# Products by C shared between VectorE and GpSimd in an eight-slot pattern, and a first group with all its z ahead of its first scan

### Which function is being tuned?

```python
xn = x * rsqrt(mean(x * x) + EPS) * norm_w          # norm_w is folded into in_proj_w
x_inner, z = split(xn @ in_proj_w.T, 2)             # 1024 channels each
xc = silu(causal_conv4(x_inner) + conv_b)           # u
x_ssm = xc @ x_proj_w.T                             # B (16), C (16), dt (1) of each token
dt = softplus(x_ssm[..., -1:] * dt_w + dt_b)
h_t = exp(dt_t * A) * h_(t-1) + (dt_t * u_t) * B_t  # 16 states per channel
y_t = sum_n(h_t * C_t) + D_param * u_t
out = (y * silu(z)) @ out_proj_w.T + residual
```

### Which lines change?

GpSimd multiplies the slots with slot % 8 in (1, 4, 6) by C, three of eight in place of two of eight. `SUMS` gives TensorE's order of sums within a group: in each eight slots it is 0, 2, 1, 3, 5, 4, 7, 6, and the waits on `ns_done` follow that order. In the first group all four z projections are made ahead of the first scan, two of them through parts of `psA` that are free then (`zbank`); the second half of its dt stays in its slots. The scaling of the input projection by norm_w goes from GpSimd (four operations at the end of the attention) to ScalarE (two ahead of the last unit's `ointT_out`, two behind it).

```diff
@@ -264,11 +264,6 @@
             for k in range(EC):
                 ins = pool.tensor_scalar(w["diag"][:, k, :], w["half"][:], skip[:, k:k + 1], None, ALU.mult)
             ins.then_inc(w["tables_made"], 1)
-            pool.wait_ge(w["win_in"], 16)
-            for k in range(DC):
-                ins = pool.tensor_scalar(w["win"][:, k, :], w["win"][:, k, :], w["vec"][:, k:k + 1], None, ALU.mult)
-            ins.then_inc(w["win_scaled"], 1)
-
         @block.vector
         def _(dve):
             ch = Chain(dve, dchain)
@@ -522,7 +517,17 @@
                 for p in range(2):
                     unit(2 * i + 1 + p, 1 - p)
             unit(U - 1, 1, after=False)
+
+            def scale_win(k):
+                act.activation(w["win"][:, k, :], w["win"][:, k, :], ACT.Copy, scale=w["vec"][:, k:k + 1]).then_inc(w["win_scaled"], 1)
+
+            act.wait_ge(w["in"], 64)
+            act.wait_ge(w["win_in"], 16)
+            scale_win(0)
+            scale_win(1)
             ointT_out(U - 1)
+            scale_win(2)
+            scale_win(3)
 
         @block.tensor
         def _(pe):
@@ -707,7 +712,6 @@
 XSLOT = [3, 7, 11, 15]
 ZSLOT = [19, 23, 26, 29]
 OFFSET = 6
-ZFIRST = [19, 21, SLOTS, SLOTS + 2]
 TSLOT = [1, 2]
 CSLOT = [8, 10]
 PSLOT = [18, 19]
@@ -717,8 +721,11 @@
 DSLOT = [[22, 23, 24, 25], [27, 28, 30, 31]]
 SSLOT = [27, SLOTS + 1]
 LEAD = 2
-POOLQ = 1
+POOLED = [s for s in range(SLOTS) if s % 8 in (1, 4, 6)]
+KEPT = [s for s in range(SLOTS) if s not in POOLED]
 BEHIND = 4
+SUMS = [[4 * (s // 4) + r for r in ([0], [], [2], [1, 3], [], [1], [0], [3, 2])[s % 8]] for s in range(SLOTS)]
+SUMMED = [r for late in SUMS for r in late]
 EARLY = 4
 PARTS = [0, 2, EARLY, EC]
 DUSLOT = [0, 4, 12]
@@ -786,12 +793,19 @@
     sp.dma_start(w["vec"][:], io["vec"]).then_inc(w["in"], 16)
 
 
-ORDER = [n + 1 - (n >= POOLQ) for n in range(NQ)]
-
-
-def products(g, s):
-
-    return 3 * EC * g + 3 * (s // 4) + ORDER[s % 4]
+def count(slots, g, s):
+
+    return len(slots) * g + sum(1 for r in slots if r <= s)
+
+
+def last_of(slots, q):
+
+    return max((s for s in slots if s % 4 == q), default=None)
+
+
+def first_of(slots, q):
+
+    return min((s for s in slots if s % 4 == q), default=None)
 
 
 def mamba(nc, io, c, xres, statsin, statsout, w, w1_in):
@@ -854,6 +868,12 @@
                 return psA[:, j // 2].rearrange("p n b t -> p (n b t)")[:, j % 2 * 512:j % 2 * 512 + 512].rearrange("p (n t) -> p n t", n=PAIR)
             return psP[:]
 
+        def zbank(g, j):
+
+            if type(g) is int and g == 0 and j in (1, 2):
+                return bank(0, j - 1)
+            return psP[:]
+
         def turn(g, a):
 
             if a and type(g) is int and g == 0:
...
@@ -913,7 +933,8 @@
                 if s < 4:
                     pool.wait_ge(bB_in[q], 16 * g + 16)
                 if not (type(g) is int and g == 0 and s < RING):
-                    pool.wait_ge(ns_done, SLOTS * g + s - RING + 1)
+                    f, r = (g, s - RING) if s >= RING else (g - 1, s - RING + SLOTS)
+                    pool.wait_ge(ns_done, SLOTS * f + SUMMED.index(r) + 1)
                 pool.tensor_tensor(hs[:, s % RING], duT[:, s // 4, :].unsqueeze(1).to_broadcast([P, NQ, TG]),
                                    bc[:, 0, q * NQ:(q + 1) * NQ, :], ALU.mult).then_inc(dbu_made, 1)
 
@@ -926,20 +947,21 @@
 
             def read_out(g, s):
 
-                if s == POOLQ:
-                    pool.wait_ge(bC_in[POOLQ], 16 * g + 16)
+                q = s % 4
+                if s == first_of(POOLED, q):
+                    pool.wait_ge(bC_in[q], 16 * g + 16)
                 pool.wait_ge(scan_made, SLOTS * g + s + 1)
                 h = hs[:, s % RING]
-                pool.tensor_tensor(h, h, bc[:, 1, POOLQ * NQ:(POOLQ + 1) * NQ, :], ALU.mult).then_inc(hc2_made, 1)
+                pool.tensor_tensor(h, h, bc[:, 1, q * NQ:(q + 1) * NQ, :], ALU.mult).then_inc(hc2_made, 1)
 
             def group(g, p, before=True, after=True):
                 for s in range(SLOTS):
                     if s and s in DUSLOT:
                         inputs(g, DUSLOT.index(s), p)
                     drive(g, s)
-                    if s >= BEHIND and (s - BEHIND) % 4 == POOLQ:
+                    if s - BEHIND in POOLED:
                         read_out(g, s - BEHIND)
-                    elif before and (s - BEHIND) % 4 == POOLQ:
+                    elif before and s - BEHIND + SLOTS in POOLED:
                         read_out(g - 1, s - BEHIND + SLOTS)
                 if after:
                     inputs(g + 1, 0, 1 - p)
...
@@ -1000,12 +1024,12 @@
                 dve.wait_ge(dA_made, n)
                 dve.wait_ge(dbu_made, n)
                 a, b = psA[:, s % 2].rearrange("p n b t -> p (n b t)"), hs[:, s % RING].rearrange("p n t -> p (n t)")
-                dve.tensor_tensor_scan(b if s % 4 == POOLQ else a, a, b, 0.0, ALU.mult, ALU.add).then_inc(scan_made, 1)
+                dve.tensor_tensor_scan(b if s in POOLED else a, a, b, 0.0, ALU.mult, ALU.add).then_inc(scan_made, 1)
 
             def read_out(g, s):
 
                 q = s % 4
-                if s < 4:
+                if s == first_of(KEPT, q):
                     dve.wait_ge(bC_in[q], 16 * g + 16)
                 dve.wait_ge(scan_made, SLOTS * g + s + 1)
                 dve.tensor_tensor(hs[:, s % RING], psA[:, s % 2].rearrange("p n b t -> p n (b t)"),
...
@@ -1056,14 +1080,20 @@
                     prepare(g, s + SLOTS, p)
                     if after:
                         prepare(g + 1, s, 1 - p)
-                    if s % 4 != POOLQ:
+                    if s in KEPT:
                         read_out(g, s)
                     if after:
                         complete(g + 1, s, 1 - p)
 
-            for s in range(SLOTS):
-                prepare(0, s, 0)
-                complete(0, s, 0)
+            for j in range(NP):
+                convolve(0, j)
+                finish_u(0, j, 0)
+                if j == 2:
+                    finish_z(0, 0, 0, True)
+            for j in range(1, NP - 1):
+                finish_z(0, j, 0, True)
+            softplus(0, 0)
+            finish_z(0, NP - 1, 0, True)
             group(0, 0, before=False)
             with dve.Fori(0, NG // 2 - 1) as i:
                 ch.enter(i, 2 * 2 * NP)
@@ -1085,12 +1115,11 @@
                 if s in (0, 4 * EARLY):
                     act.wait_ge(dt_made, 2 * g + 1 + s // (4 * EARLY))
                 if not (type(g) is int and g == 0 and s < 2):
-                    if (s - 2) % 4 == POOLQ:
-                        act.wait_ge(scan_made, SLOTS * g + s - 1)
-                    elif s < 2:
-                        act.wait_ge(hc_made, products(g - 1, s - 2 + SLOTS))
+                    f, r = (g, s - 2) if s > 1 else (g - 1, s - 2 + SLOTS)
+                    if r in POOLED:
+                        act.wait_ge(scan_made, SLOTS * f + r + 1)
                     else:
-                        act.wait_ge(hc_made, products(g, s - 2))
+                        act.wait_ge(hc_made, count(KEPT, f, r))
                 k = s // 4
                 act.copy(psA[:, s % 2, :, :, 0:1], nil[:])
                 d = dtT[:, k, :].rearrange("p (b t) -> p b t", b=BG)[:, :, 1:L]
...
@@ -1197,8 +1229,23 @@
             act.activation(decay[:], decay[:], ACT.Exp).then_inc(aexp_made, 1)
             act.wait_ge(zeros_made, 2)
             act.wait_ge(ready, 2)
-            for s in range(SLOTS):
-                prepare(0, s, 0)
+            for a in range(2):
+                turned(0, a, True)
+            for j in range(NP):
+                pad(0, j)
+                tanh_x(0, j)
+                if j == 2:
+                    tanh_z(0, 0, True)
+                if 0 < j < NP - 1:
+                    carry(0, j - 1)
+            tanh_z(0, 1, True)
+            rows_out(0)
+            soften(0, 0, 0)
+            soften(0, 0, 1)
+            tanh_z(0, 2, True)
+            soften(0, 0, 2)
+            soften(0, 0, 3)
+            tanh_z(0, 3, True)
             act.wait_ge(ready, 3)
             for s in range(LEAD):
                 decays(0, s)
@@ -1212,20 +1259,22 @@
 
         @block.tensor
         def _(pe):
-            def add_states(g, s, p):
+            def begin_states(g, k, p):
+
+                if not (type(g) is int and g == 0 and k < 2):
+                    pe.wait_ge(gate_made, EC * g + k - 1)
+                pe.matmul(psY[:, k % 2, 0:TG], diag[:, k, :], uT[p][:, k, :], start=True, stop=False)
+
+            def add_states(g, s):
 
                 k = s // 4
-                if s % 4 == 0:
-                    if not (type(g) is int and g == 0 and k < 2):
-                        pe.wait_ge(gate_made, EC * g + k - 1)
-                    pe.matmul(psY[:, k % 2, 0:TG], diag[:, k, :], uT[p][:, k, :], start=True, stop=False)
-                if s % 4 == POOLQ:
-                    pe.wait_ge(hc2_made, EC * g + k + 1)
+                if s in POOLED:
```

(65 more changed lines are left out.)

### What did one profiled run look like?

One profiled execution on the slowest core, in us unless ns is written; L12 is line 12 of the kernel. 1 busy time (PEld: TensorE's weight loads), 2 busy tenths in 40 slices (PEclk: granted clock), 3 DMA queues, 4 the chain that ended last, 5 costly groups with the idle time before them and its releaser, 6 DMA issues. The chain is left out here.

```text
span 2257.8 us, 28329 instructions
## 1 busy us (share of the span) xinstructions
PE 1874.7 (83%) x8877; PEld 1437.7 (64%) x8910; DVE 1714.9 (76%) x2171; ACT 1211.5 (54%) x2613; POOL 1113.0 (49%) x573
## 2 busy tenths in 40 slices
PE   5889999899999755789898898989898864577777
PEld 4778888788878634567766676667766652234443
DVE  5555545545554554999999999999999995898885
ACT  2333333333334325685766758585766654666665
POOL 3221122212120326687777878777777971344442
PEclk9899999999999977999999999999999997798888
DMA  7000001000010102020100102020201204000000
GB/s 255 19 19 19 19 19 37 19 19 19 20 36 0 75 2 76 1 78 1 63 16 33 47 4 75 1 79 1 70 9 41 112 1 177 0 14 14 14 14 19
DMA packets 27422, 86.58 MB, mean 38 GB/s; under 512 B 4408, under 2 KB 5696, under 8 KB 23616
## 3 DMA queue, kind: packets, MB, share of 16 engines
q1 hardware_dynamic: 27328, 85.45, 10.6%
HBM read 80.98 MB, written 4.46 MB: 38 GB/s over the span
## 5 line engine op out<-in xcount | busy, mean ns | idle before, releaser
L1227 PE MATMUL psY<-hs,half_ident 128*128 128x256 f32 x2048 | 529.6, 408 | 135.8 <-POOL hs L933 74.9
L917 POOL TENSOR_TENSOR hs<-duT,bc 128x1024 f32<-128x1024 f32 x256 | 596.1, 2358 | 1.6 <-POOL duT L925 1.5
L1227 PEld LDWEIGHTS psY<-hs,half_ident 128*128 128x128 f32 x2048 | 408.1, 204 | 241.8 <-POOL hs L933 87.3
L1003 DVE TENSOR_TENSOR_SCAN psA<-psA,hs 128x1024 f32<-128x1024 f32 x192 | 439.5, 2289 | 38.5 <-ACT psA L1099 30.8
L1099 ACT ACTIVATE psA<-dtT,decay 128x252 f32<-128x252 f32 x1024 | 423.6, 460 | 0.2
L360 DVE TENSOR_REDUCE nmax<-psS 128x2 f32<-128x512 f32 x128 | 88.4, 691 | 273.8 <-PE psS L599 273.4
L477 ACT ACTIVATE prob<-psS,nmax 128x256 f32<-128x256 f32 x256 | 107.5, 471 | 311.5 <-DVE nmax L360 311.5
L933 POOL TENSOR_TENSOR hs<-hs,bc 128x1024 f32<-128x1024 f32 x64 | 156.6, 2446 | 191.9 <-DVE hs L1003 191.7
L1011 DVE TENSOR_TENSOR hs<-psA,bc 128x1024 f32<-128x1024 f32 x192 | 233.8, 1218 | 4.5
L242 POOL COPY qblk<-qT 32x512 f32<-32x512 f32 x64 | 38.8, 606 | 394.8 <-DVE qT L353 392.8
L1249 PE MATMUL psP<-xnT,winT 128*128 128x256 f32 x960 | 219.8, 382 | 5.3 <-DVE zs L974 5.1
(11 more groups left out here) (229 smaller groups left out, 3324.7 us busy)
## 6 DMA issues: line engine op xcount, KB each, us to landing
bc<-ssm_rows SPq DMA_DIRECT2D x64, 512.0 KB, 3.8
ctx_raw<-in_ctxT SPq DMA_DIRECT2D x16, 1024.0 KB, 4.8
w_raw<-in_w SPq DMA_DIRECT2D x2, 4096.0 KB, 18.1
xres<-in_x SPq DMA_DIRECT2D x4, 1024.0 KB, 14.6
winT<-in_win SPq DMA_DIRECT2D x1, 4096.0 KB, 12.4
winT<-in_w SPq DMA_DIRECT2D x1, 4096.0 KB, 14.8
out_x<-out_row SPq DMA_DIRECT2D x16, 256.0 KB, 2.0
wkv_raw<-in_wkvT SPq DMA_DIRECT2D x2, 1024.0 KB, 10.2
```

The lines of the kernel that those rows point to most:

```text
L917: pool.tensor_tensor(hs[:, s % RING], duT[:, s // 4, :].unsqueeze(1).to_broadcast([P, NQ, TG]), bc[:, 0, q * NQ:(q + 1) * NQ, :], ALU.mult ...
L1003: dve.tensor_tensor_scan(b if s % 4 == POOLQ else a, a, b, 0.0, ALU.mult, ALU.add).then_inc(scan_made, 1)
L1227: ins = pe.matmul(psY[:, k % 2, 0:TG], half[:], hs[:, s % RING, n, :], start=False, stop=(s % 4 == 3 and n == NQ - 1))
```

### How long did it take before?

| what | value |
|---|---|
| median of 3 runs | 2255.59 us (2249.04 to 2257.16) |
| profiled execution, its own time | 2259.54 us |
| its span | 2257.8 us |
| busy share of the span: PE, DVE, ACT, POOL | 83%, 76%, 54%, 49% |
| Mamba stage, first scan to last | 864.5 to 1866.8 us |
| scans (L1003), all | 256, of about 2.29 us |
| drives by GpSimd (L917), all | 256, 596.1 us |
| products by C: VectorE (L1011), GpSimd (L933) | 192, 233.8 us; 64, 156.6 us |
| sums by TensorE (L1227) | 529.6 us busy, 135.8 us idle before them |
| weight scaling by GpSimd (L269) | 781.9 to 803.9 us |

### What was predicted before the run?

The prediction took VectorE to bound the scan groups. It summed 22 us for the products and 12 us for the first group to 34 us, so 2255.6 - 34 = 2222 us, 8 times in 10 between 2206 and 2241.

### What happened to the run time?

Run time went down by 1.6%.

The changed kernel takes 2216.3 us (median of 6 runs, 2210.8 to 2221.1) against 2253.7 us for the kernel before (6 runs, 2249.0 to 2257.2): a ratio of 0.9836, 95% interval 0.9814 to 0.9857. The forecast was 2222 us with a range of 2206 to 2241. The time fell as forecast, but in part for other reasons. The span of the profiled execution went from 2257.8 to 2217.7 us.

The account below looks back on a forecast made before the run.

Parts of the forecast that it names:

- The first group: First of eight scan groups: making all z before the first scan removes VectorE's 11.68 us wait for late decays; 12 us.
- The weight scaling: Scaling of the input projection's weights, moved from GpSimd to ScalarE: slack on either engine, so it counts nothing.
- The products: Seven groups that also prepare the next: moving 4 of VectorE's 24 products to GpSimd saves 3.2 us each, 22 us.
- discount: Same seven groups: 3.2 us counted instead of 4.9, for TensorE about 93% full and VectorE's slots sometimes shorter than GpSimd's.
- The last group: Last scan group, without preparation: with 9.9 us more work GpSimd takes over from VectorE as the bound; nothing counted.
- The way to the other side: Scan groups: late GpSimd products delay TensorE's sums and free ring buffers, 64 us lost, 2269 us; slower by over 0.5%: 0.03.

Follow-up runs that it names:

- one product in four: The changed kernel with one of four products on GpSimd again and sums in slot order, keeping the moved scaling and new first group: 2230.6 us, ratio 0.9882.

### Why was the prediction right on the time, and where its terms were wrong?

**The main cause.** The kernel became 37 us faster, and three parts share it. Moving the weight scaling off GpSimd gave 15.1 us by itself, the largest part: a kernel with this alone took 2242.5 us against 2257.6. Making all z ahead of the first scan (with the first group's new order) gave 11.9 us more (2230.6 us). The eight-slot pattern gave the rest, 6 to 10 us in two comparisons that are each uncertain by 7 to 9 us.

**The first group, forecast 12 us: the size came out, the mechanism only by half.** The step was that the next tokens' copy into `xnT` waits for the last z, so ScalarE's next decays come late and VectorE waits 11.68 us; with all z ahead of the scan the whole wait would go. A kernel with the scaling and the new first group took 2230.6 us where one with the scaling alone took 2242.5, 11.9 us less. But in its trace VectorE's wait had shrunk to 5.69 us and the first group by 6.2. The other half was TensorE standing for GpSimd's first product in the order of its sums (6.68 us before, 7.26 in this kernel), which the rows behind the forecast don't show. It went only with the eight-slot pattern and its new order of sums. What made up the size in the profiled executions was 1.8 us between the start of the Mamba stage and the first scan and 3.0 us in groups two to seven, which the forecast didn't count.

**The weight scaling, forecast zero: wrong, it gave 15.1 us.** The step was "the scaling has slack on either engine". It looked at when the scaled weights were needed, and they were indeed ready at 803.9 us, before their first use at 814.4. It did not look at what the scaling did to VectorE while it ran. Three tensor_scalar of VectorE, 0.4 to 0.5 us of work each, took 5.73, 5.54 and 5.54 us beside GpSimd's four scalings of 5.5 us. They lie on the only path out of the attention. With the scaling on ScalarE they took 0.49, 0.43 and 0.43 us, and the Mamba stage began 17.6 us earlier in the profiled executions. This could be read in the trace of the kernel before: the middle one of the three has a median of 0.43 us over its 16 units and a largest of 5.54.

**The products, forecast 22 us: right in direction, 6 to 10 us in size.** The step was that VectorE saves 3.2 us in each of the seven groups that also prepare the next one, 4.9 us less a discount for GpSimd and TensorE being nearly full. VectorE did drop 32 products of 1217 ns, 39 us. The discount had the wrong reason. GpSimd was busy 84% of a full group and TensorE 89%, so neither was full; but the two adds per group that end the softplus now begin while a GpSimd operation runs and wait for its end. The 16 adds took 19.3 us before, 34.4 and 43.7 us in two executions of the changed kernel. With the adds left out in both, the pattern was worth 22.7 us (2199.9 against 2222.7 us on one chip). With each add replaced by a maximum over the same elements, which reads one SBUF input, the kernel took 2206.2 us against 2217.9, and none of the 16 took over 1.22 us. So without the adds' wait the pattern is worth about what was forecast, and with it over half is lost. The agreement with 22 us is partly luck, since these 22.7 us include the 5 us of the first group's wait and 4 us in the last group, neither of which the forecast counted for the products. Even the 6 to 10 us are not all from the full groups: groups two to seven took 757.8 us before and 757.4 and 747.8 us in the two executions of the changed kernel, and 754.3 with one product in four.

**What still lies between 22 and 39 us** was not isolated, but the traces show where most of it lies. In the pair without the add, VectorE waited for ScalarE 36.4 us between 1000 and 1700 us with three of eight and 21.5 us with one of four. Nearly all of that growth is ahead of the convolutions (15.6 against 0.5 us). With the add in place these waits ahead of the convolutions are 16.4 us against 1.6 before, while those ahead of the scans fell from 14.9 to 6.9: together with one small wait VectorE waited for ScalarE 25.4 us against 16.5 before, 9 more. Why ScalarE's results come late is not shown; that the out-of-order sums delay TensorE's projections is only argued.

**The last group, forecast nothing: wrong, it gave 3.2 us.** The step was that GpSimd, read as busy 98.4 of 110 us there, takes over as the bound. The stretch read began 21.6 us too early, inside the group before. In the last group itself GpSimd was busy 87.5 of 105.2 us, so 9.9 us more still fit: afterwards it was busy 98.5 of 102 us and VectorE 101.0, and VectorE was still the busier one.

**The way to the other side** had TensorE's sums slip by 2 us for each extra product, so that ring buffers come free late and the kernel takes 2269 us. GpSimd's waits for those sums came, 22.8 us between 1000 and 1600 us, but VectorE waited for GpSimd's drives nowhere there.

**The total came out near** (2222 forecast, 2216 measured) because the 15 us that the forecast left out for the scaling and the 12 to 16 us that it had too many for the products nearly cancelled. That is luck.

### What carries over to other kernels?

When work goes to or from GpSimd, read two sums: its own time, and what VectorE does meanwhile. List VectorE's operations with two SBUF inputs and its tensor_scalar operations from SBUF to SBUF in that stretch, and compare their duration with the same line elsewhere; a line of 0.43 us that takes 5.5 at one place is a wait that no idle column shows. Put long GpSimd operations where VectorE has none of these on the critical path. Giving one input of such an operation to PSUM may help too: no run here tried it for the add, but the products and scans with one input in PSUM kept their 1.22 and 2.28 us.

Read a group from its first scan to its last. A window that takes in 21.6 us of the group before made GpSimd look like the next bound where it wasn't. And when one wait is removed, look at what its releaser was itself waiting for: half of the 11.68 us belonged to a second cause in the same chain.

A forecast that lands inside its range is not yet understood: here runs that added the parts one after the other showed two of three terms to be off by 12 us or more, in opposite directions.

### What did the runs show of the hardware that was not expected?

- A wait between VectorE and GpSimd is counted as busy time, on both engines: an add of 1.2 us is listed with 3.03 us and the GpSimd product behind it with 3.33 us, where its median is 2.35. The profile gives VectorE 27.2 us of work for nine adds that need 10.8, and no row of waits has it.
- The loser can wait for more than one operation: an add of 1.2 us took 12.31 us while GpSimd ended a drive and ran a product and three more drives back to back, in one of two profiled executions of the same kernel. In the other the longest was 3.1 us. The other 29 adds that waited in these two executions each waited only until the next end of a GpSimd operation. The runs of the changed kernel in one job also spread more (2213.0 to 2227.2 us) than those of the one-in-four kernel (2228.4 to 2233.4); that the long wait causes this was not tested.
- The moment counts, and not only how busy GpSimd is. With one product in four none of the 16 adds began while GpSimd worked and none waited; with three of eight 15 of 16 did.
- ScalarE scales 128x2048 elements in 1.95 us (3.89 for two), GpSimd in 5.4 to 5.6 us.
